# Two heads of a pair side by side in two halves of the partitions, in the first cross-attention of a four-block kernel

## The edit

Each head of a pair gets its own half of the partitions. The stacks are 128 partitions high: head 0 of a pair has three parts of 16 rows, a maximum's high and low row behind them, from partition 0 on, and head 1 the same from partition 64 on. A matmul then contracts over 48 or 50 partitions of one half for one head, and the masked zeros and their multiplication are gone; the scale of 1/sqrt(16) goes into the exponent. Both heads write different banks of PSUM. Keys and values are projected three batches ahead rather than two. A batch's keys are stacked by 24 transfers of 16 partitions (8 by SyncE, 16 by GpSimd) rather than 12 of 32 (6 and 6), and its maxima by 8 rather than 4. The queries of batches 4 to 9 and 10 to 15 are stacked in two lots by GpSimd during the loop. The zero fill is issued after the last batch's last maxima have been placed. Loops over batches are partly unrolled, and a few first products use PSUM banks that are still idle.

```diff
+        SIDE, KEYS, DOT = P // 2, 3 * DH, 3 * DH + 2
-        stkQ = sb("stkQ", [98, B, KD, JJ, QW], BF16)
-        stkK = sb("stkK", [98, 4, KD, JJ, S], BF16)
+        stkQ = sb("stkQ", [P, JJ, B, KD, T], BF16)
+        stkK = sb("stkK", [P, 4, JJ, KD, S], BF16)
+        QS = sb("QS", [P, 2, B, KD, T], BF16)
...
-        PIECES = [(jj, a, part) for a, part in ((0, 0), (1, 1), (2, 0)) for jj in range(JJ)]
+        PIECES = [(jj, h, a, part) for a, part in ((0, 0), (1, 1), (2, 0)) for jj in range(JJ) for h in range(2)]
+        K_SP, K_POOL = PIECES[0::3], PIECES[1::3] + PIECES[2::3]
+        Q_PIECES = [(jj, h, i, part) for jj in range(JJ) for i, part in ((0, 0), (1, 0), (2, 1)) for h in range(2)]
+        Q_TURN = (GB + B) // 2
...
+        def stack_queries(eng, batches, pieces, stacked):
+            for jj, h, i, part in pieces:
+                eng.dma_start(stkQ[SIDE * h + DH * i:SIDE * h + DH * (i + 1), jj, batches],
+                              QS[2 * DH * jj + DH * h:2 * DH * jj + DH * (h + 1), part, batches]).then_inc(stacked, 16)
...
 # SyncE
                 def place_maxima(n, half):
                     sp.wait_ge(turn_free, 2 * n.b + half + 1)
-                    for part in range(2):
-                        sp.dma_start(stkQ[96 + part:97 + part, bass.ds(n.b, 1), half].rearrange("o b j (h q) -> o (b j h) q", q=T),
-                                     cneg[:, n.odd, half, part, :]).then_inc(c_in[half][n.odd], 16)
+                    for h in range(2):
+                        for part in range(2):
+                            row = SIDE * h + KEYS + part
+                            sp.dma_start(stkQ[row:row + 1, :, bass.ds(n.b, 1), half, :].rearrange("o j b q -> o (j b) q"),
+                                         cneg[JJ * h:JJ * (h + 1), n.odd, half, part, :]).then_inc(c_in[half][n.odd], 16)
...
 # TensorE
                 def scores(b, j):
...
                     for c in range(SC):
-                        last = nc.tensor.matmul(psST[:C, j % 2, c, :QW],
-                                                stkK[:, b.slot, j // JJ, j % JJ, c * C:(c + 1) * C],
-                                                stkQ[:, bass.ds(b.b, 1), j // JJ, j % JJ, :].rearrange("p o q -> p (o q)"),
-                                                start=True, stop=True)
+                        for h in range(2):
+                            side = slice(SIDE * h, SIDE * h + DOT)
+                            last = nc.tensor.matmul(psST[:C, j % 2, h, c * T:(c + 1) * T],
+                                                    stkK[side, b.slot, j % JJ, j // JJ, c * C:(c + 1) * C],
+                                                    stkQ[side, j % JJ, bass.ds(b.b, 1), j // JJ, :].rearrange("p o q -> p (o q)"),
+                                                    start=True, stop=True)
...
                 def maxima(n, j):
...
                     for h in range(2):
-                        last = nc.tensor.matmul(psMX[:T, h, :S],
-                                                stkQ[0:96, bass.ds(n.b, 1), j // JJ, j % JJ, h * T:(h + 1) * T].rearrange("p o q -> p (o q)"),
-                                                stkK[0:96, n.slot, j // JJ, j % JJ, :], start=True, stop=True)
+                        side = slice(SIDE * h, SIDE * h + KEYS)
+                        last = nc.tensor.matmul(maxima_of(n, j)[:T, h, :S],
...
                 def emit(p, b, n, ws, x, l):
...
-                        if w is not None and s % 2 == 0:
-                            (keys if s < 4 else vals)(w, s // 2 % 2)
                         if b is not None:
                             scores(b, s)
+                        w, t = task_at(ws, s)
+                        if w is not None:
+                            (keys if t < 2 else vals)(w, t % 2)
...
 # GpSimd
+                emit(None, None, ring(0), (ring(1), ring(2)), (ring(2), ring(3)), (ring(3), ring(4)))
+                for b in range(B + 1):
+                    n, w, x = (ring(b + d) if b + d < B else None for d in (1, 3, 4))
+                    emit(None, ring(b) if b < B else None, n, (w,) if w else (), (x,) if x else (), ())
+                last = ring(B - 1)
+                pool.wait_ge(c_in[1][last.odd], last.half * 64 + 64)
                 pool.dma_start(xd.rearrange("(n p) d -> p n d", p=P),
                                zero[:].unsqueeze(1).broadcast_to([P, NBLK, D])).then_inc(k.filled, 16)
                 pool.wait_ge(xn_done, B)
...
                 pool.wait_ge(k.filled, 16)
                 pool.wait_ge(offset_done, B)
```

The preparation ahead of the loop also changes. Before, ScalarE copied each group of queries and made two masked high parts of it and VectorE two low parts; after, each makes one part straight from PSUM:

```diff
-                        nc.scalar.activation(qf[:, m], queried(n), ACT.Identity, bias=bias[:, 0, m:m + 1]).then_inc(q_copied, 1)
...
-                        for h in range(2):
-                            nc.scalar.activation(masked[g][:, 0, :, m, h, :], qf[:, m].rearrange("p (b q) -> p b q", q=T), ACT.Copy,
-                                                 scale=pair[:, h:h + 1]).then_inc(q_hi, 1)
...
+                        nc.scalar.activation(QS[:, 0, rows(g), m, :], queried(n).rearrange("p (b q) -> p b q", q=T), ACT.Identity,
+                                             bias=bias[:, 0, m:m + 1]).then_inc(q_hi, 1)
```

More of the change, by code:

```diff
@@ L149, in l0_attention @@
         one = sb("one", [4 * KD * JJ * S // ONES, ONES], BF16)
-        psST = k.ps[:, 0:4, :].rearrange("p (u b) (two n) -> p u (b two) n", u=2, two=2)
+        psST = k.ps[:, 0:4, :].rearrange("p (u h) n -> p u h n", u=2)
         psMX = k.ps[:, 4:6, :]
@@ L159, in l0_attention @@
         raw = k.sb("a0_raw", [P, 4, KD, D], F32, early)
[L160 to L163, removed]
         early.close()
         PB = 4
-        Pf = sb("Pf", [C, PB, SC, QW], F32)
+        Pf = sb("Pf", [C, PB, 2, SC * T], F32)
         x_in, wl_in = [sem(f"xin{g}") for g in range(NG)], [sem(f"wlin{n}") for n in "qkvo"]
[L169 to L172, removed]
+        first_q = [sem(f"qfirst{q}") for q in ("sp", "pool")]
+        rest_q = sem("qrest")
+        (g_in, b_in, bo_in, id_zero, id_done, eps_set, tanh_done, st_done, var_done, root_done,
+         rstd_done, xn_done, x_full, x_hi, x_lo, w_hi, w_lo, wo_scaled, bo_scaled, q_full, q_hi, q_lo, warmed) = (
+            sem(s) for s in ("gin", "bin", "boin", "idzero", "iddone", "epsset", "tanh", "stats", "var",
                              "root", "rstd", "xn", "xfull", "xhi", "xlo", "whi", "wlo", "woscaled", "boscaled", "qfull",
-                             "qcopied", "qhi", "qlo", "warmed"))
+                             "qhi", "qlo", "warmed"))
         rows = lambda g: slice(GB * g, GB * (g + 1))
@@ L205, in run, with task_at, product, maxima_of @@
                 some = lambda r: (at(r),) if at(r) else ()
[L206 to L215, removed]
+                emit(at(-1), at(0), at(1), some(3), some(4), some(5))
+        def task_at(ws, s):
+            if len(ws) == 2:
+                return ws[s // 4], s % 4
+            return (ws[0], s // 2) if ws and s % 2 == 0 else (None, None)
+        def product(w, i):
+            early = isinstance(w.b, int) and w.b in (1, 2) and i % 2 == 1
+            return k.ps[:, 0, :] if early else psP
+        def maxima_of(n, j):
+            early = isinstance(n.b, int) and n.b == 0 and j % 2 == 1
+            return k.ps[:, 2:4, :] if early else psMX
+        def stack_queries(eng, batches, pieces, stacked):
+            for jj, h, i, part in pieces:
+                eng.dma_start(stkQ[SIDE * h + DH * i:SIDE * h + DH * (i + 1), jj, batches],
+                              QS[2 * DH * jj + DH * h:2 * DH * jj + DH * (h + 1), part, batches]).then_inc(stacked, 16)
         with nc.Block() as block:
@@ L228, in place_maxima, with stack_keys, emit @@
                     sp.wait_ge(turn_free, 2 * n.b + half + 1)
-                    for part in range(2):
-                        sp.dma_start(stkQ[96 + part:97 + part, bass.ds(n.b, 1), half].rearrange("o b j (h q) -> o (b j h) q", q=T),
-                                     cneg[:, n.odd, half, part, :]).then_inc(c_in[half][n.odd], 16)
-                def emit(p, b, n, w, x, l):
+                    for h in range(2):
[3 more added lines that the diff above has]
+                                         cneg[JJ * h:JJ * (h + 1), n.odd, half, part, :]).then_inc(c_in[half][n.odd], 16)
+                def stack_keys(w):
+                    at_least(sp, st_full, w.b * NJ - 4 * NJ)
+                    sp.wait_ge(k_free, w.b * KD + KD)
+                    for jj, h, a, part in K_SP:
+                        sp.dma_start(stkK[SIDE * h + DH * a:SIDE * h + DH * (a + 1), w.slot, jj],
+                                     KS[2 * DH * jj + DH * h:2 * DH * jj + DH * (h + 1), w.odd, part]).then_inc(k_sp[w.slot], 16)
+                def emit(p, b, n, ws, x, l):
                     if b is not None:
                         place_maxima(b, 1)
-                    for row in l:
+                    for row in l[0:1]:
                         load(row)
```

(140 more changed lines are left out.)

64 lines of the change are left out of this document (20 added, 44 removed).

## The program it belongs to

```python
def reference(x, ctx_1024, g_xattn, g_ffn, ...):       # x: 16 x 112 x 256, ctx: 16 x 375 x 256
    x = x + tanh(g_xattn[0]) * _L0_xattn_ref(_layernorm(x), ctx_1024, ...)   # the block that is changed
    x = x + tanh(g_ffn[0])   * _L0_ffn_ref(_layernorm(x), ...)               # 14 experts, top 2, and 2 shared
    x = x + tanh(g_xattn[1]) * _L1_xattn_ref(_layernorm(x), ctx_1024, ...)
    x = x + tanh(g_ffn[1])   * _L1_ffn_ref(_layernorm(x), ...)               # 4 experts, top 2
    return x

def _L0_xattn_ref(tgt, src, Wq, bq, Wk, bk, Wv, bv, Wo, bo):
    NUM_HEADS, HEAD_DIM = 16, 16
    q = einsum('btd,hdk->bhtk', tgt, Wq) + bq
    k = einsum('bsd,hdk->bhsk', src, Wk) + bk
    v = einsum('bsd,hdk->bhsk', src, Wv) + bv
    weights = softmax(einsum('bhtk,bhsk->bhts', q, k) / sqrt(HEAD_DIM))
    out = einsum('bhts,bhsk->bhtk', weights, v)
    return merge_heads(out) @ Wo + bo
```

## The kernel as it stood

| what | value |
|---|---|
| median of 3 runs | 964.19 us (961.48 to 970.35) |
| the profiled execution's own time, its span | 963.44 us, 961.7 us |
| mean granted TensorE clock of the execution | 0.913 of full |
| PE busy, share of the span | 754.5 us, 78% |
| DVE / ACT / POOL busy | 619.2 / 481.3 / 410.3 us |
| from 100 to 270 us: span, PE busy, DVE busy, ACT busy, POOL busy | 170.00, 160.96, 120.90, 100.31, 54.30 us; granted clock 1.00 |
| first product for the maxima starts | at 45.48 us |
| first scores start | at 63.89 us |
| zero fill is issued on GpSimd | at 269.91 us |
| SyncE, issue of one transfer of maxima (L230), of keys (L242) | 698 ns, 600 ns (medians) |
| GpSimd, issue of one transfer of keys (L546), of queries (L213) | 540 ns (mean), 582 ns (median) |

### Profiler output for the unedited kernel

How to read it: one execution, slowest core, us unless ns; L and a number is a source line. 1 busy time by engine, 2 the same in 40 slices (tenths; PEclk the granted TensorE clock), 3 DMA queues, 4 the chain that set the end, 5 groups by cost and what they waited for, 6 DMA issues and landing times. The chain is left out here.

```text
span 961.7 us, 20435 instructions
## 1 busy us (share of the span) xinstructions
PE 754.5 (78%) x6519; PEld 573.3 (60%) x6519; DVE 619.2 (64%) x1458; ACT 481.3 (50%) x989; POOL 410.3 (43%) x437
## 2 busy tenths in 40 slices
PE   4679999999977398979888889578777548998830
PEld 2356667667656398978666656467666526665420
DVE  8567677767664669873444444377788436666766
ACT  4736565556544467652333333245655236776632
POOL 4268323233160028881000000586856716746455
PEclk9779999999999669999999999788989868999985
DMA  6447322223170238753222221378532212323233
GB/s 159 114 103 164 92 61 67 56 64 77 30 243 9 90 88 274 236 186 114 72 66 67 68 70 48 103 192 206 162 107 67 63 53 91 115 72 96 83 90 100
DMA packets 84511, 101.50 MB, mean 106 GB/s; under 512 B 16518, under 2 KB 70758, under 8 KB 84422
## 3 DMA queue, kind: packets, MB, share of 16 engines
q1 hardware_dynamic: 69526, 68.42, 25.4%
q0 software_dynamic: 12960, 30.74, 11.4%
q10 hardware_dynamic: 1936, 1.17, 0.5%
HBM read 61.03 MB, written 24.38 MB: 89 GB/s over the span
## 5 line engine op out<-in xcount | busy, mean ns | idle before, releaser
L645 DVE TENSOR_REDUCE a_mx<-ps 112x2 f32<-112x750 f32 x128 | 119.8, 936 | 45.1 <-PE ps L323 38.7
L529 ACT ACTIVATE a_Pf<-ps 125x672 f32<-125x672 f32 x128 | 89.7, 729 | 15.6 <-PE ps L271 14.6
L323 PE MATMUL ps<-a_stkK,a_stkQ 96*112 96x375 bf16 x256 | 68.2, 349 | 20.8 <-DMA a_stkK<-a_KS 10.6
L51 PE MATMUL ps<-f_w2hi,f_hh 128*128 (+1 forms) x292 | 81.3, 278 | 3.1 <-DVE f_hl L1432 3.1
L1430 DVE CAST f_hh<-ps 128x512 bf16<-128x512 f32 x41 | 28.4, 692 | 83.9 <-PE ps L1171 83.9
L51 PE MATMUL ps<-f_w2lo,f_hh 128*128 (+1 forms) x292 | 81.2, 278 | 0.0
L51 PE MATMUL ps<-f_w2hi,f_hl 128*128 (+1 forms) x292 | 81.1, 278 | 0.0
L51 PE MATMUL ps<-f_w1hi,f_xgThi 128*128 x150 | 57.9, 386 | 23.6 <-DVE f_xgTlo L1423 17.7
L1719 POOL MEMSET a_half<- 112x2 f32 x1 | 0.1, 94 | 170.3 <-POOLq L89 170.3
L546 POOL DMA_DIRECT2D a_stkK<-a_KS x96 | 51.2, 540 | 45.7 <-DVE a_KS L612 28.9
L540 POOL TENSOR_TENSOR a_ctxL<-a_ctxF,a_ctxH 128x750 bf16<-128x750 f32 x16 | 25.7, 1604 | 104.7 <-ACT a_ctxH L429 104.7
(11 more groups left out here) (403 smaller groups left out, 2367.9 us busy)
## 6 DMA issues: line engine op xcount, KB each, us to landing
a_raw<-F_w SPq DMA_DIRECT2D x22, 512.0 KB, 5.9
f_xg<-f_xd SPq DMA_DIRECT2D x75, 128.0 KB, 2.2
f_yd<-f_yo SPq DMA_DIRECT2D x75, 128.0 KB, 1.7
f_raw<-F_w SPq DMA_DIRECT2D x14, 512.0 KB, 4.1
a_ctxF<-ctxT SPq DMA_DIRECT2D x16, 375.0 KB, 3.5
a_cR<-ctx SPq DMA_DIRECT2D x16, 375.0 KB
a_cT_first<-ctxT SPq DMA_DIRECT2D x14, 375.0 KB, 4.9
f_xd<-a_zero POOLq DMA_DIRECT2D x1, 5248.0 KB, 20.0
```

The lines of the kernel that those rows point to most:

```text
L51: ins = nc.tensor.matmul(out, l, r, start=first and i == 0, stop=last and i == len(steps) - 1)
L323: last = nc.tensor.matmul(psMX[:T, h, :S], stkQ[0:96, bass.ds(n.b, 1), j // JJ, j % JJ, h * T:(h + 1) * T].rearrange("p o q -> p (o q)"), ...
L529: nc.scalar.activation(Pf[:, s % PB], psST[:C, s % 2, :SC, :QW], ACT.Exp).then_inc(exp_done, 1)
L645: nc.vector.reduce_max(mx[:, n.odd, 2 * j:2 * j + 2], psMX[:T, :, :S], AX).then_inc(mx_red, 1)
```

## Measured

Slower: a run takes 1.9% more time than it did.

The kernel after takes 984.31 us (979.57 to 987.07), the kernel before 965.23 us over the same runs; the ratio is 1.0189, with an interval of 1.0123 to 1.0255. The change makes the kernel slower by 1.9%. The profiled execution takes 986.23 us with a span of 984.5 us.

A forecast was written before the change was run, and what follows sets the result against it. TensorE was taken to bound the loop between 100 and 270 us, busy 161 of 170 us. From 964 us, 22 for the batches and 5 for the preparation came off and 9 for the fill came on: 946 us, 926 to 968 at 8 in 10.

The forecast's parts named there:

- 9 us net: End of the first attention: the late fill costs about 12 us, less some 3 us of traffic spared the maxima.
- the 12 us: Loop's end: the fill needs 20.0 us behind the last maxima, with 7.9 us of work until the output projection.
- 3 had been taken off: Loop's end: some 3 us gained because the fill's traffic no longer holds up the maxima.
- up to 15 us of issue a batch: GpSimd in the loop: keys with the context's low part 10.2 us a batch, up to 15 while stacking queries.
- The gain of 1.4 us a batch: Loop: 1.4 us saved on each of 16 batches, 22 us in all.
- the 14.4: Loop of the kernel before: a batch of eight steps takes about 14.4 us.
- VectorE's 11.4 us a batch: Loop: VectorE has 11.4 us of work a batch, a reason that TensorE's loss can't all be gained.
- The step that two halves of the rows run at once: Loop, TensorE: both heads' products run side by side; maxima and scores lose up to 2.3 us a batch.
- up to 0.3 were forecast: Loop, TensorE: with halves shared, maxima and scores lose up to 0.3 us a step.
- the floor of 13 us: Loop: a batch taken at 13 us, given the 0.936 us reduction and the work of VectorE, SyncE and GpSimd.
- 5 were forecast: Preparation: it loses masks and copies, so the first maxima start about 5 us sooner.
- the way to the other side that the prediction named: Halves don't run at once, loads and transfers eat the preparation's gain, fill's 9 us stay: about 972 us; over 1% slower 0.12.

## Afterwards

### Why the prediction was wrong

The forecast was 946 us, 2% faster; the measured time is 984.31 us, 1.9% slower.

**The main cause is two waits that the change brought in, of about the same size.** The fill of a buffer of the next block with zeros was put behind the last maxima, and all engines stand for it at the end of the first attention. The queries of later batches were stacked behind keys, and TensorE stands for them twice in the loop. Against the kernel after, issuing the fill early gave back 10.2 us, stacking the queries ahead of the keys 10.8 us, and both 25.6 us; with both the kernel takes 958.74 us, 0.9915 of the kernel before, a gain of 7 us.

**The fill cost more than forecast.** The prediction saw this mechanism and put it at 12 us, 20.0 us to landing less 7.9 us of work beside it, or 9 us net, since the fill's traffic would no longer hold up the maxima. In the kernel after TensorE stands 16.72 us, and the same wait added alone to the kernel before cost 17.5 us (983.3 against 965.85). The term left out is GpSimd's drain behind the landing, 7.3 us in the kernel after. In the kernel before it was as long, but hidden, as it ended at 297.6 us and the loop at 302.5:

```profile
L217 POOLq DRAIN  x1: 7497/7497/7497, 290.1 to 290.1; - x1
L217 DVEq DRAIN  x1: 261/261/261, 302.2 to 302.2; - x1
```

With the late fill alone in the kernel before, the landing came 11.5 us behind the loop's end, so that the 12 us were right; the drain added 7.5 us, and the loop ended 5.3 us sooner without the fill's traffic, where 3 had been taken off. In the profiled executions the output projection then started 14.0 us later, and another 3.3 us came behind its start, where its first 16 products took 3.22 us at the lower clock level instead of 1.72; what made the 3.3 us no run separates. In the kernel after, whose loop's end runs at the lower level, the landing came 8.4 us behind it.

**Two stalls for queries were put at nothing.** The prediction knew that GpSimd has up to 15 us of issue a batch while it stacks queries, and put that into an average of 13 us a batch. But TensorE waits for a lot's last piece, and GpSimd issues that behind the keys of a batch that is wanted three batches later. TensorE stood 12.4 us in two waits, and the clock was at half around each, from 101.9 to 112.2 us and from 197.5 to 204.3. With the queries issued ahead of the keys these waits were gone and the time fell by 10.8 us, or by 15.4 us where the fill was early too.

**The gain of 1.4 us a batch was mis-sized: it was 0.7 us.** The prediction had a batch fall from 14.4 to 13 us; by the distance of the transposes of the maxima it fell from 14.99 to 14.30, so that the 14.4 was too low as well. VectorE's 11.4 us a batch was too high: 120.90 us busy in 170.00 make 10.7 in 14.99. The step that two halves of the rows run at once was right: two products for the maxima went from 0.52 to 0.37 us. The Trainium skill, TensorE: Matmul & The Clock Gate, "Why this matters for your kernels", says that matmuls with a small contraction, put in distinct row groups, run concurrently. This trace agrees: the two start 3 ns apart, 198 ns in the kernel before. By the distance of starts the products for the maxima hold TensorE 0.20 us rather than 0.36 and the score products 0.26 rather than 0.38, together 0.28 us a step, and up to 0.3 were forecast. What failed is the floor of 13 us: it was read from each engine's work in a batch and not from the waits in a step. Much of what TensorE was spared became waits. In the kernel with the fill early and the queries ahead of the keys, from 75 to 245 us (11.9 batches), it waited 10.4 us for VectorE's division and 4.2 us for ScalarE's copy, and its weight loads for the maxima 10.7 us for reductions; in the kernel before its list for this stretch has neither the division nor the copy, and 2.5 us for the reductions:

```profile
PEld ps L356 <- DVE a_mx L673: 10.7, 48, 0.5
PE ps L312 <- DVE xn L688: 10.4, 44, 0.3
PE ps L367 <- ACT a_oT L540: 4.2, 12, 0.5
```

The Trainium skill, TensorEngine Tiling (Array Packing), "PSUM Bottleneck", says that tiling speeds up TensorE but not the evacuation of PSUM, and that after a fourfold speedup the PSUM copy may become the bottleneck. The trace agrees as far as it goes: the reduction out of PSUM takes 937 ns, as before. That these waits bound the step is read from the trace; no run took them away.

**The clock was not thought of.** In the kernel after, the last projection ends at 256.8 us. Products with 48 to 50 rows, the small products with the values and transposes are left, and from 265.8 us on the granted clock is at its lower level for the rest of the loop. The kernel before with the fill moved late has no projection from 267.8 to 297 us either, but products with 96 to 98 rows, and kept the higher level. The 9.0 us ahead of the fall, and those 29.2 us (PE, PEld, DVE, ACT, POOL busy, then the granted clock, DMA's share, GB/s):

```profile
256.80:265.80 9.00, 6.80 (x125) 4.41 (x124) 6.58 (x15) 5.25 (x10) 3.05 (x7) 1.00 0.22 44
```
```profile
267.80:297.00 29.20, 21.34 (x329) 14.45 (x327) 14.40 (x38) 15.76 (x29) 7.99 (x10) 1.00 0.21 65
```

Full-height products that nobody reads, added there to the kernel with the fill early and the queries ahead of the keys, brought the mean clock of 246 to 296 us from 0.50 to 0.90 and took off 6.2 us. Whether the height of the products or the added work did it, no run separates.

An estimate from these figures adds up to about what was missed, 38 us: 8.5 us for the fill, 11 to 15 for the queries, 11 for the batches (16 times 0.7) and about 6 for the clock, though the terms overlap.

**What was right:** the preparation is shorter, the first product for the maxima starting at 38.8 us where it started at 45.5, a gain of 6.7 us where 5 were forecast. And the way to the other side that the prediction named, halves that don't run at once, did not happen; the time rose for other reasons.

### What to carry to other kernels

A background transfer that a block's end waits for has to be priced from its issue to the end of the engine's drain behind it, and compared with the work that is left, before it is put late to keep it out of others' way. Where an engine issues transfers in program order, order them by when they are first waited for, not by the loop that they belong to. When the bounding engine is spared work, look for the next chain in the same step, and at the stretch where its lighter work no longer keeps its clock.

### What the runs showed of the hardware that was not expected

- GpSimd's drain at the end of the first attention's block took 7.3 to 10.3 us in the eight kernels here, the other engines' 0.26 to 0.52 us. At the ends of four other blocks of the kernel before GpSimd's took 0.04, 3.5, 10.2 and 17.3 us. What sets its length no run shows. It cost nothing where it ended ahead of the last engine.
- With half-high products left, and TensorE's records covering 6.8 of the last 9.0 us, the clock fell to 1.2 GHz and stayed there for over 50 us; with products of 96 to 98 rows, covering 21.3 of 29.2 us, it stayed at 2.4 GHz. Six wasted full-height products in every second step kept it at the higher level for most of that time.
- Products issued head by head still started in pairs 3 to 4 ns apart and took 0.33 us for six, as when the halves took turns. Which product started beside which the records don't show.
- A GpSimd transfer of keys took 487 ns to issue with 16 partitions and 540 ns with 32 (means): twice the transfers were nearly twice the time.
